# Mamba segment sums as two fp32r products: a rounded part spread by GpSimd, the rest by ScalarE

### What does this kernel compute?

```python
dt = softplus(dt + dt_bias)          # per token and head, 8 heads
A = -exp(A_log)
# step over the tokens:
dA = exp(dt_t * A)
h = h * dA + dt_t * x_t * B_t
y = einsum('bhpn,bn->bhp', h, C_t)
```

### What does the change do?

`la` is rounded to fp32r (`la_hi`), and the rest `la - la_hi` is kept in fp32r too (`la_lo`). GpSimd spreads `la_hi`, ScalarE spreads `la_lo` with eight scaled copies of the mask a chunk (one for each head), and TensorE adds up two fp32r products where it took one fp32 product. The mask `gt` is copied to fp32r once. The buffers `a_log` and `warm` are merged into others.

```diff
-            la_t = sb("la_t", [P, LA_T, NH, P])
+            la_t = sb("la_t", [P, LA_T, NH, P], F32R)
+            la_hi = sb("la_hi", [P, CH, NH], F32R)
+            la_lo = sb("la_lo", [P, CH, NH], F32R)
+            gt_r = sb("gt_r", [P, P], F32R)
+            la_tl = sb("la_tl", [P, LA_T, NH, P], F32R)
...
 # GpSimd, spread
-                pool.wait_ge(s["la_ready"], g + 1)
+                pool.wait_ge(s["la_parts"], 2 * g + 1)
...
-                nc.gpsimd.tensor_tensor(la_t[:, n % LA_T], bcast(la[:, c, :], 2, P), bcast(le[:], 1, NH), ALU.mult)\
+                nc.gpsimd.tensor_tensor(la_t[:, n % LA_T], bcast(la_hi[:, c, :].bitcast(F32), 2, P), bcast(le[:], 1, NH),
+                                        ALU.mult)\
                     .then_inc(s["lat_ready"], 1)
...
 # ScalarE
+            def spread_low(g, c):
+                n = CH * g + c
+                act.wait_ge(s["la_parts"], 2 * g + 2)
+                wait(act, s["seg_done"], 2 * (n - LA_T + 1))
+                for h in range(NH):
+                    i = nc.scalar.activation(la_tl[:, n % LA_T, h], le[:], ACT.Copy,
+                                             scale=la_lo[:, c, h:h + 1].bitcast(F32))
+                i.then_inc(s["latl_ready"], 1)
...
                 if scan:
                     y_squares(it)
+                if w == 0 and 0 <= g - 1 < NG:
+                    spread_low(g - 1, 3)
...
                 if ahead and w == 3:
                     conv_out(g, 4)
+                    spread_low(g, 0)
+                    spread_low(g, 1)
                 if 0 <= it + 1 < NQ and (it + 1) % SEQ != SEQ - 1:
                     b_out(it + 1)
...
                     if 0 <= g + 1 < NG:
                         h_parts(g + 1)
+                    if ahead:
+                        spread_low(g, 2)
...
 # TensorE, seg
-                    mm(proj_ps[seg_bank(c, h)][:], gt[:], flat(la_t[:, q % LA_T])[:, h * GT:(h + 1) * GT], start=True, stop=True)\
-                        .then_inc(s["seg_done"], 1)
+                    out, of = proj_ps[seg_bank(c, h)][:], slice(h * GT, (h + 1) * GT)
+                    mm(out, gt_r[:], flat(la_t[:, q % LA_T])[:, of], start=True, stop=False)
+                    if h == 0:
+                        pe.wait_ge(s["latl_ready"], q + 1)
+                    mm(out, gt_r[:], flat(la_tl[:, q % LA_T])[:, of], start=False, stop=True).then_inc(s["seg_done"], 1)
...
 # VectorE, before the loop and in softplus_out
+            nc.vector.tensor_copy(gt_r[:], gt[:])
...
                 ts(la[:].rearrange("p c h -> p (c h)"), m, DECAY_MIN, None, ALU.max).then_inc(s["la_ready"], 1)
+                dve.wait_ge(s["la_ready"], g + 1)
+                nc.vector.tensor_copy(la_hi[:], la[:]).then_inc(s["la_parts"], 1)
+                dve.wait_ge(s["la_parts"], 2 * g + 1)
+                tt(la_lo[:], la[:], la_hi[:].bitcast(F32), ALU.subtract).then_inc(s["la_parts"], 1)
```

More of the change, by code:

```diff
@@ L184, in whole_layer @@
             dt_bias = sb("dt_bias", [P, CH, NH])
-            a_log = sb("a_log", [P, CH, NH])
             a_neg = sb("a_neg", [P, CH, NH])
@@ L223, in whole_layer @@
             items_i = sb("items_i", [P, NE + 2], I32)
-            spec, warm = sb("spec", [P, 6]), sb("warm", [P, 1])
+            la_hi = sb("la_hi", [P, CH, NH], F32R)
+            la_lo = sb("la_lo", [P, CH, NH], F32R)
+            gt_r = sb("gt_r", [P, P], F32R)
+            la_tl = sb("la_tl", [P, LA_T, NH, P], F32R)
+            spec = sb("spec", [P, 8])
             tally = sb("tally", [P, 2, NE + 2])
@@ L297, in whole_layer @@
             "x_loaded0", "x_loaded1", "x_loaded2", "ss_ready", "ms_ready", "rs_ready", "xn_ready", "ht_done",
-            "h_hi_ready", "h_lo_ready", "dt_done", "soft_in", "soft_exp", "soft_link", "la_ready", "cum_done",
+            "h_hi_ready", "h_lo_ready", "dt_done", "soft_in", "soft_exp", "soft_link", "la_ready", "la_parts", "latl_ready", "cum_done",
             "pex_ready", "dtend_ready", "lat_ready", "seg_done", "decay_ready", "tile_done", "raw_ready",
@@ L369, in _ @@
                 sp.dma_start(dst[:], io[src]).then_inc(s["small_in"], 16)
-            for dst, src in ((dt_bias, "dt_bias"), (a_log, "a_log")):
+            for dst, src in ((dt_bias, "dt_bias"), (a_neg, "a_log")):
                 for c in range(CH):
@@ L821, in _ @@
                         h_parts(g + 1)
+                    if ahead:
+                        spread_low(g, 2)
                 if it == NQ - CH:
-                    nc.scalar.activation(warm[:], half[:, 0:1], ACT.Silu)
+                    nc.scalar.activation(spec[:, 6:7], half[:, 0:1], ACT.Silu)
                 if NQ - CH <= it < NQ - 1:
@@ L1330, in _ @@
             dve.wait_ge(s["small_in"], 16 * SMALL_DMAS)
-            ts(a_neg[:], a_log[:], A_LOG_MAX, None, ALU.min).then_inc(s["a_exp"], 1)
+            ts(a_neg[:], a_neg[:], A_LOG_MAX, None, ALU.min).then_inc(s["a_exp"], 1)
             dve.wait_ge(s["iota_ready"], 2)
```

### What did one profiled run look like?

The page is one execution under the profiler, slowest core; times in us unless marked ns, Lnnn a source line. Parts: engine busy times, 40 slices in busy tenths (PEclk is TensorE's granted clock), DMA queues, the critical chain, the costliest instruction groups (busy, mean ns, idle before and its releaser), DMA issues. The chain is left out here.

```text
span 1232.6 us, 21819 instructions
## 1 busy us (share of the span) xinstructions
PE 1124.0 (91%) x7492; PEld 992.6 (81%) x7493; DVE 682.6 (55%) x1651; ACT 619.8 (50%) x1276; POOL 372.4 (30%) x331
## 2 busy tenths in 40 slices
PE   0799999999999999888999999999999999899996
PEld 0577777777777777678999999999999987788885
DVE  3567676767677765675432323323232347688875
ACT  1655656565645554333454444545354444555653
POOL 1213131516152524247331212404130225334100
PEclk9899999999999998988999999999999999999998
DMA  3030101111111101227431313213131223113101
GB/s 109 5 107 1 40 1 40 35 40 35 39 35 39 35 23 35 86 77 245 154 111 43 111 43 111 93 64 108 51 111 43 68 77 107 56 52 99 57 18 52
DMA packets 41204, 81.70 MB, mean 66 GB/s; under 512 B 6704, under 2 KB 30896, under 8 KB 39856
## 3 DMA queue, kind: packets, MB, share of 16 engines
q1 hardware_dynamic: 23632, 35.47, 8.5%
q0 software_dynamic: 7440, 35.66, 8.4%
q10 hardware_dynamic: 10064, 9.70, 2.2%
HBM read 48.05 MB, written 31.72 MB: 65 GB/s over the span
## 5 line engine op out<-in xcount | busy, mean ns | idle before, releaser
L1548 DVE TENSOR_TENSOR e_h_lo<-e_bank,e_h_hi 128x512 fp32r<-128x512 f32 x148 | 102.0, 691 | 294.8 <-ACT e_bank L743 291.6
L1137 PE MATMUL e_bank<-e_x_hi,e_w_hi 128*128 128x256 f32 x592 | 170.8, 289 | 2.8 <-issue 2.5
L1154 PE MATMUL e_bank<-e_w_hi,e_h_hi 128*128 128x256 f32 x592 | 171.2, 289 | 1.4 <-issue 0.9
L1138 PE MATMUL e_bank<-e_x_lo,e_w_hi 128*128 128x256 f32 x592 | 169.6, 286 | 2.2 <-issue 2.2
L1139 PE MATMUL e_bank<-e_x_hi,e_w_lo 128*128 128x256 f32 x592 | 169.6, 286 | 1.1 <-issue 1.1
L1156 PE MATMUL e_bank<-e_w_hi,e_h_lo 128*128 128x256 f32 x592 | 167.7, 283 | 1.2 <-issue 1.2
L1155 PE MATMUL e_bank<-e_w_lo,e_h_hi 128*128 128x256 f32 x592 | 167.6, 283 | 0.3 <-issue 0.3
L741 ACT ACTIVATE e_h_hi<-e_bank 128x512 fp32r<-128x512 f32 x148 | 88.4, 598 | 81.4 <-PE e_bank L1139 72.0
L1137 PEld LDWEIGHTS e_bank<-e_x_hi,e_w_hi 128*128 128x128 f32 x592 | 115.5, 195 | 6.0 <-issue 6.0
L1412 DVE SCALAR_TENSOR_TENSOR conv<-raw,conv_w,conv 128x512 f32<-128x512 f32 x120 | 96.0, 801 | 41.7 <-ACT conv L661 38.7
L1138 PEld LDWEIGHTS e_bank<-e_x_lo,e_w_hi 128*128 128x128 f32 x592 | 115.6, 195 | 1.9 <-issue 1.9
(11 more groups left out here) (247 smaller groups left out, 2701.4 us busy)
## 6 DMA issues: line engine op xcount, KB each, us to landing
e_stage<-in_w POOLq DMA_DIRECT2D x9, 2048.0 KB
e_x_rows<-sent_rows SPq DMA_DIRECT2D x37, 256.0 KB
back_rows<-e_y_rows ACTq DMA_DIRECT2D x37, 256.0 KB
x_in<-in_x SPq DMA_DIRECT2D x8, 512.0 KB, 4.2
x_res_dram<-x_res SPq DMA_DIRECT2D x8, 512.0 KB, 2.9
f_res<-x_res_dram SPq DMA_DIRECT2D x8, 512.0 KB
out<-f_out_t SPq DMA_DIRECT2D x8, 512.0 KB
back_rows<-zeros SPq DMA_DIRECT2D x12, 256.0 KB, 3.4
```

The costliest lines, as they stand in the source:

```text
L1137: mm(out, w1h[:, k, t], x_hi[:, k], start=k == 0, stop=False)
L1138: mm(out, w1h[:, k, t], x_lo[:, k], start=False, stop=False)
L1154: mm(out, eh_hi[:, k, t], w2h[:, k], start=k == 0, stop=False)
L1548: tt(flat(eh_lo[:, 2 * p:2 * p + 2]), h_ps[p][:], flat(eh_hi[:, 2 * p:2 * p + 2]).bitcast(F32), ALU.subtract).then_inc(es["h_lo_ready"], 1)
```

### How fast was the old version?

| what | value |
|---|---|
| time, median of 3 runs | 1232.31 us (1230.84 to 1234.15) |
| the profiled execution: its own time | 1234.45 us |
| its span | 1232.6 us |
| busy over the span: TensorE, VectorE, ScalarE, GpSimd | 1124.0, 682.6, 619.8, 372.4 us |
| busy from 300 to 400 us: TensorE, VectorE, ScalarE, GpSimd | 91.4, 69.6, 54.6, 32.1 us |

### What did the forecast say?

In the Mamba stage TensorE is busy 91 to 94%, ScalarE about 55%; new ScalarE work outweighs TensorE's gain. 2.7 us lost less 1.0 gained a group gives 12 to 14 us in all: 1244 us, range 1226 to 1262.

### Did it help?

New time over old: 1.0286, so slower.

| what | before | after |
|---|---|---|
| time, median of 10 executions | 1231.4 us (1229.3 to 1235.4) | 1272.0 us (1253.8 to 1275.3) |
| ratio to before, 95% interval | | 1.0286 (1.0247 to 1.0326) |
| the profiled execution: its own time | 1234.45 us | 1274.8 us |
| its span | 1232.6 us | 1272.9 us |
| mean granted clock of TensorE, share of 2.4 GHz | 0.979 | 0.943 |

The change made the kernel slower, by 40.6 us in the medians and by about 35 us by the ratio. The ratio in the table is lower than that of the medians (1.033), because it leaves out executions that lie more than 1.5% above the fastest of the same kernel, as the profiled one does. The spread of the changed kernel follows the clock: the execution of 1253.8 us had a mean granted clock of 0.962, those from 1271.9 to 1275.3 had 0.947 to 0.951.

A forecast was written before the change was run, and what follows sets the result against it.

The forecast's parts named there:

- the sum: Mamba stage: 2.7 us lost, 1.0 gained, 1.7 us a group; 12 to 14 us in all with the first group.
- The first group: One of eight groups, not run beside the scan; its cost was only included in the 12 to 14 us in all.
- The price of a copy: ScalarE, eight scaled copies of 128 columns a chunk: 0.3 us each, 2.4 us a chunk, 77 us in all.
- The delay of the exponential: ScalarE copies of chunks 0 and 1, 4.8 us into 2.14 us idle before b_tok, delay the exp by 2.7 us.
- Copies for chunks 2 and 3 fall into idle time: ScalarE in each group: the scaled copies of chunks 2 and 3 fall into idle time.
- What is left of the shorter products: TensorE segment products: only the second half of chunks 2 and 3 keeps its gain, about 1 us a group.
- the 0.9 us a chunk: TensorE: four fp32 segment matmuls take 1.95 us, fp32r about 1.05; gain 0.9 us a chunk, 29 us over 32 chunks.
- The net delay a group: Seven of eight groups, beside the scan: 2.7 us lost less 1.0 gained, 1.7 us a group.

The follow-up runs named there:

- the first experiments: Four kernels: full change without copies 1240.8 us, with the old fp32 product 1267.0, with copies for chunks 2 and 3 only 1245.7, with filler at w = 3 1260.1.

### Why was the prediction wrong?

The forecast was slower, 1244 us in a range of 1226 to 1262; measured were 1272.0 us. The direction was right, the size was not.

**Main cause of the outcome.** In the last turn of each group, ScalarE's sixteen copies for chunks 0 and 1 stand ahead of a chain (the b_tok copy and the exponential of the segment sums) for which TensorE waits: they delay it directly, and with the stalls TensorE also loses clock. Without any copies the kernel took 1240.8 us, with those for chunks 2 and 3 alone 1245.7 us, with all 1272.0 us; on the old fp32 product the copies alone made it 1267.0 us. When TensorE's stalls were filled with useless repeats, the full change took 1249.0 us, with the clock at 0.975 to 0.983 instead of 0.943 to 0.962. So 23 us of the 40.6 (13 of 35 by the ratios) went with the filler, and 18 to 22 us stayed. The profiles give an estimate of the same split: of the 40.3 us between the spans, 7.1 arise in the first group, about 15 are six times the 2.4 us that a group still costs at a clock of 0.98 to 1.00, and the other 18 to 19 went with the lowered clock. About half and half is as much as this shows. The two halves of the change do not share the clock loss cleanly: alone, each lowers the mean clock by 0.022 (from 0.982 to 0.960, with the products only and with the copies only), and together they lower it to 0.951.

**The step that failed: the sum, 1.7 us a group and 12 to 14 us in all, held every TensorE instruction at the speed of the kernel before.** It counted a stall by its own length only. Lost was also the clock: after stalls of 1.22, 2.11 and 0.58 us within 9 us, the granted clock fell to 0.53 for the next 10 us, and a step of the scan took 3.52 us instead of 1.90. The mean granted clock from 100 to 200 us went from 1.00 to 0.90.

**The first group: sized too low.** Seven groups at 1.7 us are 11.9 us, so the sum left the first group about 2 us at most; it cost 7.1 us. There the copies hold back the first exponential of the segment sums by 4.4 us (64.31 against 59.95 us), and the copies of chunks 2 and 3 a raw copy, so that TensorE waits 2.35 us instead of 0.75. Without copies this group was only 0.3 us longer than before.

**The price of a copy: right.** Forecast 0.3 us for each scaled copy of 128 columns and 77 us in all; measured 77.0 us, and sixteen in 4.77 us. The Trainium skill ("ScalarE: Activation LUTs", section "What ACT_TABLE_LOAD costs") gives 186 ns plus 0.833 ns a column, plus about 93 ns for a pointer operand: an estimate of 386 ns for 128 columns. The trace agrees with 388 ns.

**The delay of the exponential: right.** Forecast was that the copies of chunks 0 and 1 push the exponential of the segment sums back by 2.7 us; from the squares of the gated output (y_sq), which stand ahead of the copies, to that exponential the trace shows 5.04 us before and 7.48 us after, 2.4 us more. What the sum lacked is the second wait: TensorE also waits for the copies themselves inside the segment product of chunk 0, 12.0 us in six groups.

**Copies for chunks 2 and 3 fall into idle time: right but for the first group.** With these copies alone the kernel took 1245.7 us, 4.9 us over the one without copies, with overlapping intervals. In the profiled executions the first group was 1.6 us longer with them.

**What is left of the shorter products: the term was near, its consequence missed.** Forecast was 1.0 us a group; in a group of the kernel without copies that stayed at full clock it was 1.5 us (59.4 against 60.9). But the rest of the 0.9 us a chunk did not vanish quietly, as the sum had it. It became idle time: in the kernel without copies, TensorE stood for 26.6 us instead of 14.2 at three kinds of wait between 88 and 500 us, the clock fell to 0.955 to 0.965, and the new products alone made the kernel 0.9% slower (1240.8 us). With filler in those stalls it took 1223.9 us, ratio 0.9975 (0.9945 to 1.0005), no more than level with the kernel before.

**The net delay a group: a little low.** Forecast 1.7 us and 12 to 14 us in all. With the stalls of each group's last turn filled and the clock at 0.98 to 1.00, a group of the full change took 64.8 us against 62.3, 2.4 us more; the kernel filled everywhere was 18 to 22 us over the kernel before, its filler included. Part of this may be the wait inside the segment product of chunk 0 (2.16 us in one group), behind which the hand-on of the state stands; no run shows it.

What stays open: how the 25 us between the two filled kernels, with the copies and without (1249.0 and 1223.9 us), divide between ScalarE's late exponential and the wait for the copies in chunk 0. No kernel separated the two.

### What carries over to other kernels?

When an engine is made to wait in several places close together, price the wait and the clock behind it: look for stretches of the trace in which TensorE already idles, and ask whether the change lengthens them, even by making TensorE's own work shorter. Before adding work to an in-order engine, compare it with the idle time just ahead of the next instruction that another engine waits for; 4.8 us a group into a gap of 2.1 us cost 21 to 26 us here, the same amount in gaps that mostly held it 3 to 5. Do that for the first group as well, whose gaps differ. A quick test for a clock loss is useless work in the stalls: if the kernel gets faster by more than its executions spread, the clock was a part of the price.

### What did the runs show that was not expected?

Stalls far shorter than the stretch at low clock behind them can be followed by it: 3.9 us of stalls in 9 us were followed by some 13 us at about half speed (an estimate from the clocks of 0.53 and 0.79 in two stretches of 10 us), although TensorE was busy again at once (9.42 of 10 us). It does not happen in every group. The executions of the changed kernel spread over 21.5 us (1253.8 to 1275.3), those of the kernel before over 6.1 us beside them and 12.7 us beside the first experiments.

The kernel before has some of this itself, and without long stalls. TensorE alone (busy, granted clock, DMA share, GB/s):

```profile
440.00:450.00 10.00, 9.27 (x57) 1.00 0.06 16
450.00:460.00 10.00, 9.07 (x59) 0.97 0.13 52
460.00:470.00 10.00, 10.00 (x40) 0.52 0.15 52
```

Its longest idle time from 445 to 460 us was 0.93 us. The full change with filler everywhere shows the same three times: its clock was 0.72, 0.66 and 0.66 from 220, 350 and 400 us on, for 10 us each, with no idle time above 0.92 us in the 10 us ahead. So stalls are one thing that goes ahead of the low clock and not the only one; what else does is not shown. Beside the experiments its fastest execution had clock 0.992 and took 1223.2 us, the slowest of the first set 0.976 and 1235.9 us.
